# Four graph layers on one core: all 782 row fetches of attention 1 issued behind the scatter of logits

### What does this kernel compute?

```python
x = (node_features @ W).reshape(N, H, C)
loop = jnp.arange(N, dtype=edge_index.dtype)
src = jnp.concatenate([edge_index[0], loop])
dst = jnp.concatenate([edge_index[1], loop])
a_src = jnp.einsum('nhc,hc->nh', x, att_src)
a_dst = jnp.einsum('nhc,hc->nh', x, att_dst)
alpha = jax.nn.leaky_relu(a_src[src] + a_dst[dst], NEG_SLOPE)
amax = jax.ops.segment_max(alpha, dst, num_segments=N)
alpha = jnp.exp(alpha - amax[dst])
asum = jax.ops.segment_sum(alpha, dst, num_segments=N)
alpha = alpha / (asum[dst] + EPS)
msgs = x[src] * alpha[:, :, None]
out = jax.ops.segment_sum(msgs, dst, num_segments=N)
...
x = _layernorm(x + _L0_gnn_ref(x, ...))   # attention 1, 8 heads
x = _layernorm(x + _L1_gnn_ref(x, ...))   # three sums over neighbours with dense layers
x = _layernorm(x + _L2_gnn_ref(x, ...))   # attention 2, 4 heads
x = _layernorm(x + _L3_gnn_ref(x, ...))   # three weighted sums over neighbours
```

### What does the change do?

The number of columns that the start fetches ahead of the scatter goes from 32 to 0. The same number is the first column of the fetches behind the scatter, so all 782 are issued there. Which columns are fetched, their order, buffers and waits stay as they are, and so does the scratch area, whose place in the fetch buffers hangs on `begun`.

```diff
     first = True
-    fetched = 32
+    fetched = 0
     begun = 2
     sums_of = (0, 2, 6)
```

### Where does the old version spend its time?

The page is one execution under the profiler, slowest core; times in us unless marked ns, Lnnn a source line. Parts: engine busy times, 40 slices in busy tenths (PEclk is TensorE's granted clock), DMA queues, the critical chain, the costliest instruction groups (busy, mean ns, idle before and its releaser), DMA issues. The chain is left out here.

```text
span 6531.2 us, 39746 instructions
## 1 busy us (share of the span) xinstructions
PE 3273.6 (50%) x11920; PEld 2059.0 (32%) x11920; DVE 2921.5 (45%) x6046; ACT 1846.6 (28%) x2024; POOL 3352.5 (51%) x3337
## 2 busy tenths in 40 slices
PE   3000000000000199999999601111149999999999
PEld 2000000000000187777778501000025445444544
DVE  4766667599910034445668435555572000000111
ACT  2443343000000177566667413323331000000000
POOL 6777776787777656556767277777740000000000
PEclk7555555555555599999999855555569999999999
DMA  4556654069910177334358423333358888888887
GB/s 138 208 209 215 228 210 153 18 233 365 365 41 0 53 221 225 116 106 117 113 175 253 149 85 118 109 117 118 114 172 260 291 293 289 291 297 292 289 300 259
DMA packets 503386, 1242.17 MB, mean 190 GB/s; under 512 B 113886, under 2 KB 162500, under 8 KB 494468
## 3 DMA queue, kind: packets, MB, share of 16 engines
q1 hardware_dynamic: 382324, 1113.19, 49.6%
q0 software_dynamic: 119824, 125.65, 8.1%
q10 hardware_dynamic: 1024, 0.79, 0.0%
HBM read 861.79 MB, written 377.50 MB: 190 GB/s over the span
## 5 line engine op out<-in xcount | busy, mean ns | idle before, releaser
L389 POOL DMA_INDIRECT gb<-rows,src x1564 | 1485.8, 950 | 526.1 <-issue 475.1
L791 PE MATMUL psum<-gb,big 128*128 128x512 f32 (+1 forms) x3822 | 1585.4, 569 | 2.5 <-DVE gb L815 2.0
L628 POOL DMA_INDIRECT plane<-total,cell x782 | 842.8, 1078 | 517.0 <-DVE begun L609 185.0
L1148 ACT CAST strips<-gb 128x1024 fp32r<-128x1024 f16 (+1 forms) x764 | 804.9, 1077 | 1031.4 <-DMA gb<-plane 912.3
L1131 PE MATMUL psum<-strips,high 128*128 128x512 f32 (+1 forms) x1274 | 395.2, 398 | 1144.4 <-DVE strips L815 1140.3
L628 POOL DMA_INDIRECT plane<-begun,cell x782 | 817.7, 1046 | 238.3 <-issue 237.7
L791 PEld LDWEIGHTS psum<-gb,big 128*128 128x128 f32 x3822 | 694.0, 191 | 772.2 <-issue 772.2
L1915 ACT COPY gb<-turned 128x1632 f32<-128x1632 f32 (+3 forms) x138 | 450.7, 3266 | 722.0 <-DVE turned L2008 722.0
L1131 PE MATMUL psum<-strips,ring 128*128 128x512 f32 (+1 forms) x2548 | 607.0, 393 | 8.8 <-issue 5.9
L1131 PEld LDWEIGHTS psum<-strips,high 128*128 128x128 f32 x1274 | 221.9, 189 | 1204.0 <-issue 1156.5
L1935 PE MATMUL psum<-identity,end_top 128*8 128x128 f32 (+1 forms) x2 | 0.7, 374 | 1090.4 <-DVE end_top L2014 1090.4
(11 more groups left out here) (340 smaller groups left out, 3936.4 us busy)
## 6 DMA issues: line engine op xcount, KB each, us to landing
gb<-plane SPq DMA_DIRECT2D x588, 512.0 KB, 4.5
gb<-plane SPq DMA_DIRECT2D x294, 576.0 KB, 4.8
plane<-turned SPq DMA_DIRECT2D x49, 3200.0 KB, 28.2
gb<-plane SPq DMA_DIRECT2D x588, 256.0 KB
gb<-plane SPq DMA_DIRECT2D x294, 288.0 KB
plane<-turned SPq DMA_DIRECT2D x49, 1600.0 KB, 10.9
runs<-gb SPq DMA_DIRECT2D x33, 1748.0 KB, 6.1
runs<-gb SPq DMA_DIRECT2D x33, 1610.0 KB, 5.7
```

Of the source, the lines that this page charges most:

```text
L389: m.s_rows[b % BUFS].up(nc.gpsimd.indirect_dma_start(m.batch(b, columns, row)[:, j, 0:width], None, table, bass.IndirectOffsetOnAxis(ap=m. ...
L628: done.up(m.nc.gpsimd.indirect_dma_start(plane, bass.IndirectOffsetOnAxis(ap=m.cell[:, r:r + 1], axis=0), total[:, r:r + 1], None), 16)
L791: mm = nc.tensor.matmul(m.psum[:, self.bank(r, 0, i), 0:nodes], rows, slot[:, a:a + nodes], start=(s == 0), stop=False)
L1148: m.s_strip_act.up(nc.scalar.copy(out, landed))
```

### How fast was the old version?

| what | value |
|---|---|
| median of 3 runs | 6540.1 us |
| the profiled execution | 6532.98 us, span 6531.2 us |
| POOL busy | 3352.5 us (51% of the span) |
| VectorE (DVE) busy | 2921.5 us (45%) |
| TensorE (PE) busy | 3273.6 us (50%) |
| ScalarE (ACT) busy | 1846.6 us (28%) |
| column fetches, both attentions (L389) | 1564, 950 ns each |

### Faster or slower?

About level: a run takes 0.35% more time than it did.

| | before | after |
|---|---|---|
| median, 9 runs each | 6540.61 us (6537.53 to 6544.75) | 6563.18 us (6560.55 to 6567.33) |
| ratio | | 1.0035, 95% interval [1.0025, 1.0045] |
| profiled execution | 6532.98 us | 6564.67 us |
| POOL busy | 3352.5 us | 3344.9 us |

The kernel became 22.6 us slower; 29.5 us had been forecast, in a range that holds the measured time. In microseconds the interval of the ratio reaches from 16 to 29, so the forecast lies at its upper end. The two traces show where time moves; how much slower the kernel became is read from the medians.

What follows compares the result with a forecast made beforehand. POOL's gather queue was taken to set the pace of attention 1: fetches 34.3 us later, less a 4.7 us wait, end it 29.6 us later. All behind moves along: 6540.1 + 29.5 = 6569.6 us, range 6561 to 6577.

Steps and rivals of the forecast that it cites:

- POOL and not VectorE sets the pace: Attention 1: POOL issues a fetch every 1.26 us without slack, while VectorE has slack in nearly every batch.
- the fetches ahead hold the scatter up by 6 us: Start of attention 1: the 32 early fetches delay the scatter by only 6 us and fill 34 us of POOL's time.
- The forecast start of the fetches, 137.3 us: Behind the scatter in attention 1: POOL begins its fetches at 143.3 - 6.0 = 137.3 us.
- 4.7 us come back because the early wait for a stored batch disappears: Attention 1: fetch 69 goes out near 224 us, long after the store, so POOL's 4.7 us wait disappears.
- The forecast for the end of attention 1, 29.6 us later: End of attention 1: 34.3 us of later fetches less the 4.7 us wait gives 29.6 us.
- VectorE starts batch 0 about 1 us later: Batch 0 of attention 1: its 23 columns land only at about 169 us; VectorE began at 168.00 before.
- all behind attention 1 moves as a whole: End gathers, cells and counting layers are released by attention 1's end and move with it, 29.6 us.
- The strongest way to the other side: Attention 1: VectorE's and ScalarE's chain sets the end, logits 6 us sooner count, 6534 us; chance of faster 0.02.

### Why was the prediction right, and 7 us too high?

**The main cause.** The kernel became slower because POOL, which sets the pace of attention 1, stands idle until the row numbers of the scatter are there. It issues an indirect transfer every 1.25 us (0.95 busy, 0.30 between two), and before the change it began at 37.12 us with 32 fetches while VectorE was still working the row numbers out. After the change it begins at 73.02 us with the scatter. That is 35.9 us of POOL's work shifted; the fetch that ends attention 1 came 33.1 us later (1150.1 against 1117.0 us). With 16 of the fetches put back POOL idled 15.5 us ahead of the scatter, attention 1 ended 11.5 us later and the kernel took 14.4 us more than before. With 28 put back POOL did not idle, attention 1 ended 3.5 us earlier and the kernel took as long as before (6531.2 against 6533.4 us).

**Point by point.**

- That POOL and not VectorE sets the pace: right. With 28 unused fetches issued behind the scatter attention 1 ended 34.1 us later than after the change. With the same 28 in POOL's idle time ahead of the scatter it ended within 0.5 us of where it ends after the change. VectorE's wait for fetched rows grew from 244.2 to 278.2 us.
- That the fetches ahead hold the scatter up by 6 us: a little too much. The row numbers were there 0.6 us later in the trace of after, and POOL needed about 0.9 us from their end (72.13) to its first scatter (73.02), so the scatter and the logits came only 4.5 us sooner. The forecast start of the fetches, 137.3 us, was 138.61.
- That 4.7 us come back because the early wait for a stored batch disappears: right, the wait is gone. That leaves 35.9 - 4.7 = 31.2 us, and 33.1 were measured. The median fetch took 947 ns in the trace of after and 944 ns in that of before; over 782 fetches that would be 2.3 us, about the 1.9 us that are missing, but no run separates it. The forecast for the end of attention 1, 29.6 us later, was 3.5 us too low.
- That VectorE starts batch 0 about 1 us later: 5.5 us (173.46 against 168.00 us), of no consequence, since the fetches behind it pace the batches.
- That all behind attention 1 moves as a whole: this step failed. The kernel scatters 782 columns of counts behind attention 1. VectorE counts the last column at 1815.4 us before the change, 433 us ahead of the last scatter, so POOL's time per scatter is the time of that stage. It took 1054.8 us before the change and 1049.0 us after it, and 1047.5 us in a second trace of the changed kernel, which in that measurement was 23.5 us slower than before.
- The strongest way to the other side, 6534 us, needed VectorE's and ScalarE's chain to set the end. With batch 0 fetched in time, at 16 fetches ahead, the kernel was still 14.4 us slower than before, so that chain does not.

How much comes back behind attention 1 is seen best in two kernels on one chip, both with 28 unused fetches, issued behind the scatter in one and ahead of it in the other. The table has how much later each point comes, in us, and the difference of the medians:

| | end of attention 1 | last scatter of counts | first ends of attention 2 | profiled execution | medians |
|---|---|---|---|---|---|
| after against before | 33.1 | 27.6 | 30.5 | 31.7 | 22.6 |
| 28 unused fetches behind the scatter against the same ahead of it | 34.6 | 25.9 | 27.0 | 26.1 | 24.3 |

In the second row 8.7 us are given back by the last scatter of counts, 7.8 of them within that scatter, and the medians are 10.3 us closer than the ends of attention 1. In the first row 5.8 us come back in the scatter and most of it is lost again later, so this pair of traces by itself does not account for the 22.6 us of the medians; the trace of before is of an execution 7.6 us faster than its median. The forecast was thus wrong twice, in opposite directions: 3.5 us too little in attention 1, and some 8 to 10 us behind it that it put at nothing. That it came within 7 us is in part luck.

The timeline of POOL in a stretch of that stage shows what a few nanoseconds are, first of the kernel before, then of the kernel after:

```profile
1889.28 0.97 POOL L628 DMA_INDIRECT plane<-begun,cell  x1 [0.30 <-issue]
...
1912.22 0.97 POOL L628 DMA_INDIRECT plane<-begun,cell  x1 [0.30 <-issue]
```

```profile
1890.03 0.96 POOL L628 DMA_INDIRECT plane<-begun,cell  x1 [0.30 <-issue]
...
1912.80 0.96 POOL L628 DMA_INDIRECT plane<-begun,cell  x1 [0.30 <-issue]
```

Both stretches are 18 scatters long: 22.94 us before, 22.77 after, 1.274 against 1.265 us for one. Over 782 of them that is 7 us; the whole stage shows 5.8. VectorE is idle in both stretches, so it is not work of VectorE that slows the scatters here.

**Why the scatters became faster.** In the five traces whose first indirect transfer on POOL is a fetch (32, 28, 16 or 1 fetches ahead, or 28 unused ones) the scatter of counts took 1054.8 to 1056.7 us, with a median of 969 to 972 ns for one. In the three where it is a scatter (the changed kernel twice, and the one with 28 unused fetches behind the scatter) it took 1047.1 to 1049.0 us, a median of 958 to 962 ns. Neither POOL's idle time nor the number of fetches ahead explains it: one single fetch ahead leaves 34.6 us of idle time and takes the slow form, 31.9 us more than the kernel before against 22.6 and 23.5 us without that fetch. The intervals of these ratios overlap (1.0037 to 1.0064 against 1.0025 to 1.0045), so it is the traces, not the times alone, that carry this step. Both forms were seen on one chip, so it is not the chip. It is not a matter of the counts either: the scatters of logits differ by as much, in the kernel before and after:

```profile
L1438 POOL DMA_INDIRECT spread<-big,spread_row x98: 963/969/2185, 77.5 to 3787.5; - x98
```

```profile
L1438 POOL DMA_INDIRECT spread<-big,spread_row x98: 957/962/2244, 73.0 to 3816.0; - x98
```

The median fetch shows no such split: 944 to 947 ns in all eight. Why the first transfer should matter to the scatters was not found, and what is written here is which kernels go together, not a mechanism.

The Trainium skill, in "Perfetto Trace Analysis", section "DMA Instruction — SWDGE (GPSIMD)", says that the profiler ends such an instruction when the last of the processors that write its descriptors is done, not when the data have moved. The trace agrees: a fetch is busy for 0.95 us, and its data land a median of 2.6 us after the issue. By this the 7 to 14 ns lie in the issuing of a scatter, not in its data.

### What carries over to other kernels?

When one queue sets the pace and its next job waits for another engine, any job of that queue that is ready should fill the gap: here 28 fetches filled it, 16 left 14 us on the table and none left 23. Where the queue's work is fixed, its idle time at the start comes back nearly one for one at the end of the stage: against the kernel with 28 fetches ahead, 15.5 us of idle time ended attention 1 15.0 us later and 35.9 us ended it 36.6 us later. Fillers help only if they are work that has to be done anyway. And a shift of one stage is carried to the end only as far as the later stages keep their durations: compare the length of each later stage, not only the end of the one that changed. And compare each run with the old kernel on the same chip: the same kernel took 6533.4 us in one set of runs and 6540.6 us in another, as much as the effects behind attention 1.

### What did the runs show of the hardware that was not expected?

- POOL's median time to issue an indirect scatter of counts was 958 to 962 ns in programs whose first indirect transfer is a scatter and 969 to 972 ns in those where it is a fetch, in eight traces. The cause is open.
- An indirect fetch of 32 elements per row took POOL as long to issue as one of 152: 951 against 954 ns in the mean and 944 ns in the median for both, in the kernel with 28 unused fetches in the gap.
- POOL's first scatters of a program are uneven: 1.15 us for the first and 2.24 us for the seventh after the change, 1.21 and 2.19 us for the first and the third before it, all others of the 49 scatters of logits 0.96 to 0.98 but for one of 1.13.
- A scatter took up to 9.88 us where the median is 0.97 us, before and after the change alike. The long ones were looked at in the kernel before between 1285 and 1321 us: each overlaps with a long VectorE instruction and ends 0.1 to 0.9 us after the end of one, as these rows of POOL and DVE show. That the one waits for the other is a reading of the times; no run here tests it.

```profile
1284.71 6.69 DVE L2093 TENSOR_TENSOR big<-big,hidden 128x6272 f32<-128x6272 f32 x1
1285.54 6.70 POOL L628 DMA_INDIRECT plane<-begun,cell  x1 [0.30 <-issue]
1291.43 6.69 DVE L2095 TENSOR_TENSOR big<-big,r_L_gnn_bias 128x6272 f32<-128x6272 f32 x1
1292.55 9.15 POOL L628 DMA_INDIRECT plane<-begun,cell  x1 [0.31 <-issue]
1298.16 3.43 DVE L2138 TENSOR_SCALAR gb<-big 128x6272 f32<-128x6272 f32 x1
```
